# Moving the score matmuls behind the turns in a self-attention of 32-wide heads

### Which function is being tuned?

```python
xn = _ln(x, lnx_g, lnx_b); yn = _ln(y, lny_g, lny_b)          # y is x here
q = jnp.einsum('bsc,hcd->bhsd', xn, wq)
k = jnp.einsum('btc,hcd->bhtd', yn, wk)
v = jnp.einsum('btc,hcd->bhtd', yn, wv)
a = jax.nn.softmax(jnp.einsum('bhsd,bhtd->bhst', q, k) * D ** (-0.5), axis=-1)
a = a * mask                                                   # causal, behind the softmax
o = jnp.einsum('bhst,bhtd->bhsd', a, v)
x_out = x + o.reshape(...) @ li1_w + li1_b
```

### What does the change do?

For the wide heads the scores of pair p+1 are issued at pair p, directly behind turn(p-1) and ahead of the second table's item and pv; the scores of pair 0 of the first batch are issued ahead of the loop. On VectorE the maxima of pair p+1 stand behind the copy of the turned probabilities and the reading of the items, and ahead of the row statistics. For the narrow heads the order is as it was.

```diff
-            if LEAD:
-                scores(0, 0, 0)
+            scores(0, 0, 0)
             if bias:
                 pe.wait_ge(S["bo_ready"], 1)
             for t, s in batches(pe):
                 for p in range(PAIRS):
-                    new = following(t, s, p) if LEAD else (t, s, p)
-                    if new:
+                    new = following(t, s, p)
+                    if not WIDE and new:
                         scores(*new)
                     at(AT_A, t, s, p, make)
                     e = earlier(t, s, p, 1)
                     if e:
                         turn(*e)
+                    if WIDE and new:
+                        scores(*new)
                     at(AT_B, t, s, p, make)
                     e = earlier(t, s, p, 2)
                     if e and e[2] % 2 == 1:
...
-            if LEAD:
-                maxes(0, 0, 0)
+            maxes(0, 0, 0)
             for t, s in batches(ve):
                 st.begin(t)
                 for p in range(PAIRS):
-                    new = following(t, s, p) if LEAD else (t, s, p)
-                    if new:
+                    new = following(t, s, p)
+                    if not WIDE and new:
                         maxes(*new)
                     if p == 0 and not first(t):
                         recip(t - 1, 1 - s)
...
                     at(AT_A, t, s, p, take)
                     at(AT_B, t, s, p, take)
+                    if WIDE and new:
+                        maxes(*new)
                     if p == 0 and not last(t):
                         prep.stats(ve, st, t + 1, 1)
```

### What does the profiler show before the change?

How to read it: one execution, slowest core, us unless ns; L and a number is a source line. 1 busy time by engine, 2 the same in 40 slices (tenths; PEclk the granted TensorE clock), 3 DMA queues, 4 the chain that set the end, 5 groups by cost and what they waited for, 6 DMA issues and landing times. The chain is left out here.

```text
span 2801.7 us, 48818 instructions
## 1 busy us (share of the span) xinstructions
PE 2412.6 (86%) x16107; PEld 1796.3 (64%) x16107; DVE 2004.7 (72%) x4456; ACT 1642.5 (59%) x4541; POOL 1112.0 (40%) x1577
## 2 busy tenths in 40 slices
PE   5888888887986999989974997999999789998695
PEld 4666666666984666656642775666666567765585
DVE  6999999996325777767979463777776557767565
ACT  6776777672224888865654344787877256654211
POOL 4455786865641111103321312222220155532774
PEclk7999999998996999999985998999999899999798
DMA  8500000004751000000003100000000100000376
GB/s 334 228 1 1 6 11 5 10 8 125 223 150 53 2 2 2 2 15 1 1 1 52 23 1 19 2 1 2 2 1 1 27 1 1 1 1 14 102 227 196
DMA packets 74187, 129.80 MB, mean 46 GB/s; under 512 B 29129, under 2 KB 47633, under 8 KB 69842
## 3 DMA queue, kind: packets, MB, share of 16 engines
q1 hardware_dynamic: 62418, 103.46, 12.1%
q0 software_dynamic: 9216, 19.02, 1.9%
q10 hardware_dynamic: 2304, 4.20, 0.4%
HBM read 69.23 MB, written 57.41 MB: 45 GB/s over the span
## 5 line engine op out<-in xcount | busy, mean ns | idle before, releaser
L1218 DVE TENSOR_TENSOR_SCAN s_state<-s_decay,s_state 128x4096 f32<-128x4096 f32 x32 | 280.5, 8767 | 1.5
L1090 PE MATMUL s_ysumP<-s_state,ident 128*128 128x256 f32 x1024 | 254.1, 395 | 0.0
L2181 ACT ACTIVATE s5a_prob<-s5a_scoreP,s5a_nmax 128x256 f32<-128x256 f32 x512 | 236.0, 482 | 22.7 <-DVE s5a_nmax L2353 21.0
L930 ACT ACTIVATE s_decay<-s_delta,s_aneg 128x255 f32<-128x255 f32 x512 | 211.8, 495 | 52.6 <-POOL s_delta L756 52.5
L2181 ACT ACTIVATE s2s_prob<-s2s_low,s2s_nmax 128x128 f32<-128x128 f32 (+1 forms) x512 | 225.3, 447 | 1.6 <-DVE s2s_nmax L2350 1.6
L1090 PEld LDWEIGHTS s_ysumP<-s_state,ident 128*128 128x128 f32 x1024 | 199.1, 201 | 27.4
L2353 DVE TENSOR_REDUCE s5a_nmax<-s5a_scoreP 128x4 f32<-128x1024 f32 x128 | 156.2, 1220 | 67.2 <-PE s5a_scoreP L2269 65.0
L997 PE MATMUL s_bcP<-s_bc,s_sel 96*128 96x256 bf16 x768 | 132.6, 310 | 70.9 <-DVE s_state L1228 50.4
L2350 DVE CUSTOM_DVE_ANT_0 s2s_low<-s2s_scoreP,s2s_mask 128x128 f32<-128x128 f32 (+1 forms) x512 | 151.9, 353 | 57.2 <-PE s2s_scoreP L2269 55.9
L2364 DVE TENSOR_TENSOR s5a_probT<-s5a_probP,s5a_mask 128x768 f32<-128x768 f32 x128 | 122.6, 958 | 63.1 <-PE s5a_probP L2279 62.0
L1228 DVE TENSOR_TENSOR s_state<-s_state,s_bcP 128x1024 f32<-128x1024 f32 x128 | 149.4, 1216 | 21.1 <-PE s_bcP L997 19.0
(11 more groups left out here) (674 smaller groups left out, 6328.0 us busy)
## 6 DMA issues: line engine op xcount, KB each, us to landing
sorted<-blank SPq DMA_DIRECT2D x32, 1105.0 KB, 27.8
s_state<-in_m_w SPq DMA_DIRECT2D x40, 512.0 KB, 4.1
s5n_m_w<-in_m_w SPq DMA_DIRECT2D x40, 384.0 KB, 3.8
s_decay<-sorted SPq DMA_DIRECT2D x40, 130.0 KB, 2.4
s5n_m_xin<-sorted SPq DMA_DIRECT2D x40, 130.0 KB, 3.5
s4w_mats<-s_scratch SPq DMA_DIRECT2D x4, 1024.0 KB, 13.1
s_state<-parts SPq DMA_DIRECT2D x8, 256.0 KB, 6.6
s_state<-parts ACTq DMA_DIRECT2D x8, 256.0 KB, 7.2
```

What stands on the lines that cost most here:

```text
L930: ins = nc.scalar.activation(decay[c][:, n, 1:], delta[:, c, 1:], ACT.Exp, scale=aneg[:, c, n:n + 1])
L1090: ins = nc.tensor.matmul(ysumP[:, c, :], ident[:], state[s][:, c, n, :], start=False, stop=(n == NS - 1))
L1218: nc.vector.tensor_tensor_scan(cells, flat(decay[c]), cells, 0.0, ALU.mult, ALU.add).then_inc(S["scanned"], 1)
L2181: ins = nc.scalar.activation(prob[i][:, h, a:b], (low[n % 3] if kind == "causal" else scoreP[i])[:, h, a:b], ACT.Exp, bias=nmax[:, p % 4, ...
```

### How fast was the old version?

| what | value |
|---|---|
| time, median of 3 (lowest, highest) | 2797.82 us (2797.56, 2798.39) |
| profiled execution: time, span | 2803.42 us, 2801.7 us |
| whole span: TensorE, VectorE, ScalarE, GpSimd busy | 86%, 72%, 59%, 40% |
| the wide self-attention (tiles `s5a_`): first to last score matmul | 1723.8 to 2161.4 us |
| scores `s5a_scoreP`: 1024 matmuls | 147.1 us busy |
| turns `s5a_probP`: 768 matmuls | 106.5 us busy |
| maxima `s5a_nmax`: 128 reductions | 156.2 us busy, 1220 ns each |
| probabilities `s5a_prob`: 512 activations | 236.0 us busy, 482 ns each |

### What happened to the run time?

New time over old: 1.0051, so slower.

The changed kernel takes 2812.11 us (median of 26 runs) beside 2797.82 us before (median of 27); on the same chips the ratio is 1.0051, with a 95% interval of 1.0038 to 1.0065, so it is slower by 14.3 us (10.6 to 18.2 us). The profiled execution took 2806.20 us, with a span of 2804.4 us.

The account below looks back on a forecast made before the run. The prediction took TensorE as the limit in the wide self-attention. Its terms, 1.0 + 0.2 + 0.15 + 0.05 - 0.3 = 1.1 us per batch, made about 16 us over 15 batches: 2814 us, range 2802 to 2822.

Parts of the forecast that it names:

- TensorE is the limit of the stage: Wide self-attention: TensorE busy 54.23 of 55 us; the diff removes none of its work, so only its stalls can move.
- The stall ahead of K1: Wide self-attention: with nothing between R1 and K1, K1 waits for VectorE's read of R1, about 1.0 us per batch.
- The stall ahead of Q1: Wide self-attention: only the values product (0.8 us) remains between R0 and Q1, leaving about 0.2 us of stall.
- The wait of the earlier scores for ScalarE's copies of K1 and K0: Wide self-attention: scores of pair 4 need K1's copy, costing 0.15 us; perhaps 0.05 us at K0.
- The waits on ScalarE's copies that R0 and R1 lose: Wide self-attention: R0 and R1 no longer wait for ScalarE's copy behind a turn; 0.2 to 0.3 us back.
- The sum: Wide self-attention: all terms give 1.1 us per batch, over 15 batches about 16 us slower: 2814 us.
- The other side: Wide self-attention: quicker item reader, fewer waits for probabilities and output item; some 0.5 us a batch gained, 2790 us; faster: 0.1.

### Why was the prediction right in direction and near in total, and where its terms were off?

**The main cause.** The kernel became slower because TensorE's item K1 (the second half of K's projection) now waits for VectorE to read item R1 (the turned reciprocals of the softmax sums). All items of a batch go through one PSUM buffer. Before the change the scores of a pair (1.07 us of TensorE) stood between R1 and K1 and filled the time that the read needs; the change put these scores ahead of R1. After it K1 starts 1.43 us after R1, which itself occupies TensorE for about 0.58 us: 0.85 us stalled, 0.78 us of it shown as idle, in every batch. With R1 alone moved back ahead of those scores, the stage fell from 450.0 to 439.0 us (437.5 us before the change); with that one exchange alone made in the kernel before, the stage took 448.7 us instead of 437.5 us and the kernel 1.0045 (1.0025 to 1.0064) of its former time.

**TensorE is the limit of the stage, so a reordering can only move its stalls: right.** It was busy 54.23 of 55 us before and 52.65 us after, with the same work in a batch. The relief of the other engines was worth nothing: ScalarE's wait for the maxima fell from 21.0 to 3.9 us, VectorE's wait for the scores from 65.0 to 19.4 us, and the stage grew by 12.5 us.

**The stall ahead of K1, put at 1.0 us: 0.85 us.** The mechanism was right, the size was not. The prediction took the moment when VectorE's read ended, 1.55 us after R1's start, as fixed. But before the change this read, at 1900.73 us, came only behind VectorE's copy of the turned (transposed) probabilities, 0.87 us after R1's start at 1899.86 us (the records of copy and read overlap by 0.09 us):

```profile
1899.86 0.96 DVE L2364 TENSOR_TENSOR s5a_probT<-s5a_probP,s5a_mask 128x768 f32<-128x768 f32 x1 [0.48 <-PE s5a_probP L2279]
```

With the scores ahead of R1 that copy is over when R1 starts (1897.37 us):

```profile
1896.41 0.96 DVE L2365 TENSOR_TENSOR s5a_probT<-s5a_probP,s5a_mask 128x768 f32<-128x768 f32 x1 [0.74 <-PE s5a_probP L2279]
```

VectorE then sat idle for 0.69 us and read R1 0.69 us after its start. The read ended at 1.38 us, and K1 started at 1.43 us; the 0.05 us between the two is not in the prediction's sum (1.55 less 0.58), so it hides a part of the error.

**The stall ahead of Q1, put at 0.2 us: 0.06 us.** Between item R0, which is like R1, and item Q1, a projection of the queries, only the product of probabilities and values is left. It is followed by Q1 after 0.85 us, beside 0.79 us ahead of item L, the output projection (1901.73 to 1902.52):

```profile
1893.74 0.86 PE L2299 MATMUL s5a_oP<-s5a_probT,s5a_v 128*32 128x256 f32 x16
...
1894.59 1.13 PE L2237 MATMUL s5a_itemP<-s5a_xqT,s5a_wq 128*128 128x256 f32 x4
```

It is the same error: R0 was read 0.87 us after its start before the change (1895.60 to 1896.47) and 0.70 us after it now (1893.15 to 1893.85).

**The wait of the earlier scores for ScalarE's copies of K1 and K0, put at 0.15 us and 0.05 us: 0.15 us and nothing.** From the turn (the transposes of a pair's probabilities) to the scores of pair 4 it is 0.90 us instead of 0.75 us. From K0 to V0 it is 3.72 us before and after. With R1 back in its old place, putting these two scores back as well shortened the stage by another 1.9 us and a batch by 0.15 us, from 27.63 to 27.48 us.

**The waits on ScalarE's copies that R0 and R1 lose, put at 0.2 to 0.3 us together: 0.2 us.** Behind a turn R1 started 0.86 us later before the change (1899.00 to 1899.86), while scores in that place start 0.75 us later: 0.11 us each, and the waits on ScalarE's copies are gone from the list.

```profile
1899.00 0.82 PE L2279 MATMUL s5a_probP<-ident,s5a_prob 128*128 128x128 f32 x6
```

**The sum.** Predicted: 1.1 us a batch, 16 us over 15 batches. The terms as measured are 0.85 + 0.06 + 0.15 - 0.22 = 0.84 us. From start to start, as means of the middle batches, the turn to Q1 went from 3.29 to 3.25 us, the turn to K1 from 2.50 to 3.25 us, K1 to L from 3.57 to 3.71 us, and K0 to V0 not at all: -0.04 + 0.75 + 0.14 = 0.85 us. The batch itself went from 27.52 to 28.38 us, the same within rounding, and 15 times 0.85 us is 12.8 us, beside 12.5 us on the stage. That the predicted total of 2814 us came so close to 2812.11 us is in part luck: the stage was overestimated by 3.5 us, while the measured difference of 14.3 us, with its interval of 10.6 to 18.2 us, is 1.8 us more than the stage shows. These 1.8 us are not attributed.

**The other side, a gain of some 0.5 us a batch if the item's reader were quicker and the earlier scores took away the waits for probabilities and for the output item: it did not come.** The read did end 0.17 us sooner, but those waits are not set by the scores. The weight loads of the turns waited 10.9 us in 24 times for the probabilities before and 10.3 us in 23 times after, in the same 330 us of the stage. The 0.32 us of idle time ahead of item T, the transposes of the next batch's input (waiting for VectorE to add item L), is in the traces before and after alike, as 3.8 us in 12 batches.

Two places of the Trainium skill bear on this. TensorE kept to the program's order in the stall of the changed kernel: the turn behind K1 had its probabilities at 1898.17 us (ScalarE's last instruction for that pair ends there), and yet it started at 1899.77 us, after K1, which started at 1898.80 us. "PSUM — Partial Sum Buffer", section "Engine vs sequencer instructions", of the Trainium skill says that matmuls start and complete in program order; the trace agrees. The same gap of 0.78 us ahead of the same item stands in all 12 batches of the window, 9.4 us in total. "Perfetto Trace Analysis", section "Optimization Strategy", of the Trainium skill says that a gap which repeats on the engine that should be saturated can mean too little SBUF or PSUM for the next tile; the trace agrees, as the gap ends with the read that frees the one item buffer. A second item buffer was not tried.

### What carries over to other kernels?

On an engine that runs in order and is the limit, ask of every block that is moved what its old place covered: here 1.07 us of scores hid the read of a buffer with one copy, while in the new place they hid only 0.11 us of waiting for ScalarE's copy. List the pairs of writes to each single buffer in the new order, and put between them so much work that it lasts, from the first write's end, to the end of its read. Waits that vanish on the engines that are not the limit are no evidence of a gain.

### What was not expected of the hardware?

The read that frees the buffer is not a fixed time after the write: the same VectorE operation of 0.68 us began 0.87 us after R1's start when VectorE was still copying probabilities, and 0.69 us after it when VectorE was idle. With R1 alone put back ahead of the scores it began 0.88 us after R1's start again (1898.09 to 1898.97). An order of TensorE's work thus also shifts the reader, here by 0.18 us in the helpful direction, and that more than covers the error in the largest term, 1.0 us predicted beside 0.85 us.
